# Three V units of batch 0 moved into steps 0 to 2, loads ahead of stores, the last sum and store in halves, and step bodies in another order

## What was changed

V units 1 to 3 of batch 0 (counted from 0) become the extra units of steps 0 to 2, and use the staging buffers of the later batches. SyncE loads the next rows of x, the feed-forward and Wq pieces ahead of stores. The K scaling of batch 0 is written back in PSUM, and the rotation reads it there. The last sum is added and stored in two halves. The calls in the prologue and in the step bodies of all engines stand in another order; in the bodies most shifts of t only rotate the loop. The diff is cut to the units, SyncE's order, TensorE's prologue, the step bodies, the K rotation and the end; the prologue calls of VectorE, ScalarE and GpSimd and the wait counts that follow from the moved units are left out.

```diff
...
-    FIRST, MORE = -3, 5
...
-    prologue = [("L", 0, 0), ("L", 0, 1)] + [(kind, 0, i) for kind in "KTV" for i in range(NB)]
-    at_step = {}
+    FIRST, MORE = -3, 3
...
+    prologue = [("L", 0, 0), ("L", 0, 1)] + [(kind, 0, i) for kind in "KT" for i in range(NB)] + [("V", 0, 0)]
+    at_step = {i - 1: ("V", 0, i) for i in range(1, NB)}
...
                 sp.dma_start(maskf[:, S - P:S], mask).then_inc(mask_in, 16)
             load_x0()
+            load_x(1)
             load_ident()
             load_wq(1)
+            load_mask()
             store_slot(staged[0])
             store_slot(staged[1])
-            load_mask()
+            store_slot(staged[2])
             load_wf(1)
-            load_x(1)
-            store_slot(staged[2])
             store_slot(staged[3])
+            load_wf(0)
             store_slot(staged[4])
             load_kt(1)
-            load_wf(0)
-            store_slot(staged[7])
-            store_slot(staged[5])
-            store_slot(staged[6])
             def store_wkv(i):
                 hi, lo, done = ((wkv[:, 0], wkv[:, 1], (wk_hi_done, wk_lo_done)), (wv0_hi, wv0_lo, (wv_hi_done, wv_lo_done)))[i]
...
                     load_x(b + YR)
             def body(t):
-                store_first_wv(t + 1)
-                load_x_at(t - 7)
+                store_first_wk(t - 1)
+                store_wo(t - 4)
+                load_x_at(t - 6)
+                load_wo(t - 3)
+                load_wq_at(t - 2)
+                load_wk_at(t)
+                store_slot_at(t - 2)
+                store_out_at(t - 4)
+                store_first_wq(t - 1)
+                load_x2(t - 2)
+                store_first_wv(t + 3)
+                load_wv_at(t - 2)
+                load_v_at(t - 1)
+                load_wf_at(t - 2)
                 store_wq_at(t - 4)
-                store_slot_at(t - 4)
-                load_wq_at(t - 4)
-                load_kt_at(t - 3)
-                store_first_wq(t - 2)
-                load_wf_at(t - 4)
-                load_v_at(t - 3)
-                load_wk_at(t - 1)
-                store_wo(t - 5)
-                store_out_at(t - 3)
-                load_wv_at(t - 4)
-                store_first_wk(t - 3)
-                load_wo(t - 4)
-                load_x2(t - 1)
+                load_kt_at(t)
-            store_out(B - 1)
-            sp.wait_ge(y_out, 16 * B)
+            for r in range(2):
+                sp.wait_ge(y_last, r + 1)
+                sp.dma_start(out_rows[B - 1, :, 2 * r:2 * r + 2], y_sb[:, (B - 1) % YR, 2 * r:2 * r + 2]).then_inc(y_out, 16)
+            sp.wait_ge(y_out, 16 * (B + 1))
         @block.tensor
         def _(pe):
...
+                    if n == NH - 1 and j == 1:
+                        mm.then_inc(y_half, 1)
...
             q_proj(3)
             slot(("T", 0, 1), 0)
             q_transposes(1)
+            q_transposes(2)
             slot(("T", 0, 2), 0)
-            q_transposes(2)
             slot(("T", 0, 3), 0)
+            q_transposes(3)
             slot(("V", 0, 0), 0)
-            slot(("V", 0, 1), 0)
-            q_transposes(3)
-            slot(("V", 0, 2), 0)
-            slot(("V", 0, 3), 0)
             def body(t):
-                scores(t + 1, 1)
-                transposes(t - 1, 3)
-                weighted_values(t - 2)
-                scores(t + 1, 0)
-                transposes(t, 0)
-                scores(t + 1, 3)
-                at_unit(q_transposes, t + 5)
-                transposes(t, 1)
-                scores(t + 1, 2)
-                slot_at(t + 1)
-                out_proj(t - 2)
-                transposes(t, 2)
-                at_unit(q_proj, t + 6)
+                at_unit(q_transposes, t + 6)
+                transposes(t + 1, 1)
+                slot_at(t + 2)
+                out_proj(t - 1)
+                transposes(t + 1, 2)
+                at_unit(q_proj, t + 7)
+                scores(t + 3, 1)
+                scores(t + 3, 0)
+                transposes(t + 1, 3)
+                weighted_values(t)
+                scores(t + 3, 3)
+                transposes(t + 2, 0)
+                scores(t + 3, 2)
...
+                k = heads_of(kv0_banks[c]) if b == 0 else k_row[:]
...
-                    rotate(k_a, k_b, k_row[:], ck[:, c], sk[:, c], 0)
-                else:
-                    rotate(k_a, k_b, k_row[:], ck[:, c], sk[:, c], 1)
-                    rotate(k_a, k_b, k_row[:], ck[:, c], sk[:, c], 2).then_inc(k_rope, 1)
+                    rotate(k_a, k_b, k, ck[:, c], sk[:, c], 0)
+                else:
+                    rotate(k_a, k_b, k, ck[:, c], sk[:, c], 1)
+                    rotate(k_a, k_b, k, ck[:, c], sk[:, c], 2).then_inc(k_rope, 1)
...
-                if b == B - 1:
-                    dve.wait_ge(ffn_added, 2 * B)
...
+            def add_last(r):
+                if r == 0:
+                    dve.wait_ge(y_half, 1)
+                    dve.wait_ge(ffn_added, 2 * B)
+                else:
+                    dve.wait_ge(wo_done, NH)
+                y = y_sb[:, (B - 1) % YR, 2 * r:2 * r + 2].rearrange("p j c -> p (j c)")
+                dve.tensor_tensor(y, y, bank_y[r][:], ALU.add).then_inc(y_last, 1)
...
             def body(t):
-                masked_min(t, 1)
-                wf_round_at(t - 1)
-                pT_low(t - 2, 3)
-                act_first_at(t - 3, 1)
-                act_second_at(t - 4, 2)
-                masked_min(t, 0)
                 oT_low(t - 3)
-                add_batch_at(t - 4)
                 masked_min(t, 3)
-                layernorm(t + 4, 0)
+                layernorm(t + 5, 0)
+                wf_exponent_at(t)
                 act_first_at(t - 3, 2)
                 pT_low(t - 1, 0)
-                layernorm(t + 3, 1)
+                at_unit(q_mean_square, t + 4)
+                at_unit(q_low, t + 4)
+                layernorm(t + 4, 1)
+                masked_min(t, 2)
                 act_second_at(t - 3, 0)
-                wf_exponent_at(t)
                 k_mean_square_at(t - 1)
+                k_rotate_at(t - 2, 1)
+                add_batch_at(t - 3)
+                pT_low(t - 1, 1)
+                act_first_at(t - 2, 0)
+                layernorm(t + 3, 2)
+                act_second_at(t - 3, 1)
+                centre_at(t + 1, 1)
+                wf_magic_at(t)
                 centre_at(t + 1, 0)
-                at_unit(q_mean_square, t + 4)
-                layernorm(t + 3, 2)
-                k_rotate_at(t - 2, 0)
-                k_rotate_at(t - 2, 1)
-                at_unit(q_low, t + 4)
-                centre_at(t + 1, 1)
-                masked_min(t, 2)
-                pT_low(t - 1, 1)
-                wf_magic_at(t)
-                act_second_at(t - 3, 1)
-                act_first_at(t - 2, 0)
                 slot_low(at_step.get(t))
                 pT_low(t - 1, 2)
                 inverse(t)
                 at_unit(q_rotate, t + 5)
+                masked_min(t + 1, 1)
+                masked_min(t + 1, 0)
+                act_second_at(t - 3, 2)
+                k_rotate_at(t - 1, 0)
+                pT_low(t - 1, 3)
+                act_first_at(t - 2, 1)
+                wf_round_at(t)
...
-            add_batch(B - 1)
+            add_last(0)
+            add_last(1)
...
         @block.scalar
         def _(act):
...
-                if b == 0 and m > 0:
-                    act.wait_ge(k_rope, m)
-                src = heads_of(kv0_banks[c]) if b == 0 else k_row[:]
+                k = heads_of(kv0_banks[c]) if b == 0 else k_row[:]
...
-                    i = act.activation(k_row[:, h], src[:, h], ACT.Copy, scale=k_rstd[:, h:h + 1])
+                    i = act.activation(k[:, h], k[:, h], ACT.Copy, scale=k_rstd[:, h:h + 1])
...
             def body(t):
+                pT_high(t - 2, 2)
+                softmax_exp(t - 1, 2)
+                k_squares_at(t - 1)
+                wq_high_at(t - 1)
+                gate_square_at(t - 1)
+                gate_tanh_at(t - 2)
+                k_scale_at(t - 2)
+                pT_high(t - 2, 3)
+                at_unit(q_squares, t + 4)
+                oT_high(t - 3)
+                softmax_exp(t, 1)
+                pT_high(t - 1, 0)
+                softmax_exp(t, 0)
+                at_unit(q_high, t + 4)
+                wo_high(t - 2)
                 pT_high(t - 1, 1)
+                softmax_exp(t, 3)
                 slot_high(at_step.get(t))
-                softmax_exp(t, 3)
-                pT_high(t - 1, 2)
-                softmax_exp(t, 2)
-                gate_tanh_at(t - 1)
-                wq_high_at(t)
-                k_squares_at(t)
-                gate_square_at(t)
-                pT_high(t - 1, 3)
-                at_unit(q_squares, t + 5)
-                oT_high(t - 2)
-                k_scale_at(t - 1)
-                wo_high(t - 1)
-                pT_high(t, 0)
-                softmax_exp(t + 1, 1)
-                softmax_exp(t + 1, 0)
```

(151 more changed lines are left out.)

## What the kernel has to compute

```python
xn = (x - mean(x)) / sqrt(var(x) + 1e-5)          # x: [4, 512, 256]
q, k, v = xn @ Wq, xn @ Wk, xn @ Wv               # 32 q heads, 4 kv heads of 128
q, k = rope(rms_norm(q, q_w)), rope(rms_norm(k, k_w))
p = softmax(causal(q @ k.T * 128**-0.5))          # per batch and head, 512 x 512
attn = concat_heads(p @ v) @ Wo
g, u = dot8(xn, w_gating[0]), dot8(xn, w_gating[1])   # operands rounded to fp8, hidden 1024
out = x + attn + dot8(gelu(g) * u, w_linear)
```

## Baseline

| what | value |
|---|---|
| time, median of 3 runs | 1183.92 us (1182.39 to 1184.83) |
| the profiled execution, its time and span | 1182.57 us, 1180.8 us |
| TensorE matmul (PE) busy | 1137.7 us, 96% |
| VectorE (DVE) busy | 1014.6 us, 86% |
| ScalarE (ACT) busy | 939.7 us, 80% |
| GpSimd (POOL) busy | 742.9 us, 63% |
| chain that ended last | PE 72%, DVE 18%, issue 5%, ACT 2%, DMA 1% |

### Profiler output for the unedited kernel

The page is one execution under the profiler, slowest core; times in us unless marked ns, Lnnn a source line. Parts: engine busy times, 40 slices in busy tenths (PEclk is TensorE's granted clock), DMA queues, the critical chain, the costliest instruction groups (busy, mean ns, idle before and its releaser), DMA issues.

```text
span 1180.8 us, 27065 instructions
## 1 busy us (share of the span) xinstructions
PE 1137.7 (96%) x7456; PEld 1015.9 (86%) x7456; DVE 1014.6 (86%) x2814; ACT 939.7 (80%) x3398; POOL 742.9 (63%) x938
## 2 busy tenths in 40 slices
PE   5689999999999999999999999999999999999997
PEld 4578898898888899999888899999988888988886
DVE  5899988878999977787899997888789999899984
ACT  5677888878888878977888887887788887788873
POOL 5788877767776645654666664665566665665641
PEclk9899999999999999999999999999999999999999
DMA  3763534534232142443322142243322212212111
GB/s 114 227 215 104 173 127 140 193 112 144 95 106 93 63 152 68 147 137 108 109 73 99 32 139 81 90 157 104 126 73 79 93 63 99 90 64 72 42 39 36
DMA packets 79361, 126.27 MB, mean 107 GB/s; under 512 B 5840, under 2 KB 49872, under 8 KB 74352
## 3 DMA queue, kind: packets, MB, share of 16 engines
q1 hardware_dynamic: 78176, 122.31, 31.8%
q10 hardware_dynamic: 816, 1.57, 0.4%
q0 software_dynamic: 224, 0.66, 0.2%
HBM read 87.82 MB, written 36.70 MB: 105 GB/s over the span
## 4 chain that ended last, share of the span: by engine, by line
PE 72%; DVE 18%; issue 5%; ACT 2%; DMA 1%; SPq 0%; DVEq 0%; POOL 0%; ACTq 0%
PE bank_t L677 9%; PE bank_q L546 5%; PE bank_o L548 5%; PE bank_o L546 5%; PE bank_o L547 5%; PE bank_q L548 5%; PE bank_q L547 5%; PE bank_s L546 4%; PE bank_s L548 4%; PE bank_s L547 4%; PE bank_y L714 4%; PE bank_y L716 4%; PE bank_y L715 4%; DVE probs L880 3%; PE bank_q L635 3%
## 5 line engine op out<-in xcount | busy, mean ns | idle before, releaser
L1456 POOL TENSOR_SCALAR probs<-probs,inv_sum 128x256 f32<-128x256 f32 (+3 forms) x512 | 288.0, 572 | 225.5 <-DVE inv_sum L889 225.5
L880 DVE CUSTOM_DVE_ANT_0 probs<-bank_s,maskf,q_scale 128x256 f32<-128x256 f32 (+3 forms) x512 | 277.2, 542 | 29.9 <-PE bank_s L659 28.9
L896 DVE TENSOR_TENSOR pT_lo<-bank_t,pT_hi 128x384 fp32r<-128x384 f32 (+2 forms) x512 | 231.1, 452 | 73.4 <-ACT pT_hi L1253 73.2
L1238 ACT ACTIVATE probs<-probs,exp_bias 128x256 f32<-128x256 f32 (+3 forms) x512 | 284.2, 559 | 5.9 <-DVE exp_bias L880 4.1
L1253 ACT ACTIVATE pT_hi<-bank_t 128x384 fp32r<-128x384 f32 (+2 forms) x512 | 208.7, 408 | 57.1 <-PE bank_t L677 57.0
L677 PE MATMUL bank_t<-idf,probs 128*128 128x128 f32 x1280 | 223.8, 273 | 4.2 <-POOL probs L1456 2.5
L1439 POOL TENSOR_TENSOR rope_a<-rope_a,rope_b 128x512 f32<-128x512 f32 x128 | 165.0, 1289 | 51.9 <-DVE rope_b L815 51.6
L1426 POOL TENSOR_TENSOR q_scale<-q_meansq,neg_half 128x4 f32<-128x4 f32 x128 | 131.3, 1026 | 65.2 <-DVE q_meansq L845 64.1
L714 PE MATMUL bank_y<-wo_sb,oT_hi 128*128 128x256 f32 x512 | 158.7, 310 | 4.0 <-DVE oT_lo L903 3.7
L677 PEld LDWEIGHTS bank_t<-idf,probs 128*128 128x128 f32 x1280 | 154.7, 141 | 7.4 <-issue 3.5
L546 PE MATMUL bank_s<-kt_ring,q_hi 128*128 128x256 f32 (+2 forms) x384 | 150.8, 393 | 1.2 <-DVE exp_bias L880 0.7
(11 more groups left out here) (212 smaller groups left out, 2918.8 us busy)
## 6 DMA issues: line engine op xcount, KB each, us to landing
wq_sb<-wq_split SPq DMA_DIRECT2D x24, 1024.0 KB, 5.2
wo_sb<-wo_split SPq DMA_DIRECT2D x96, 256.0 KB, 2.7
wq_split<-wq_sb SPq DMA_DIRECT2D x8, 1024.0 KB, 5.7
wo_split<-wo_sb SPq DMA_DIRECT2D x32, 256.0 KB, 2.2
kt_ring<-kt_split SPq DMA_DIRECT2D x15, 512.0 KB, 3.4
wkv<-wkv_split SPq DMA_DIRECT2D x6, 1024.0 KB, 5.7
v_cur<-v_split SPq DMA_DIRECT2D x15, 384.0 KB, 2.9
wo_raw<-in_wo SPq DMA_DIRECT2D x32, 128.0 KB, 2.4
```

Of the source, the lines that this page charges most:

```text
L880: dve.tensor_tensor_reduce(probs[:, r, tri(i)], bank_s[i % 2][:, 0:w], maskf[:, S - w:S], scale=q_scale[:, q % 2, i, n % 4:n % 4 + 1], sca ...
L896: dve.tensor_tensor(p_blocks(pT_lo, r, i, w), bank_t[i % 2][:, 0:w * P].rearrange("p (j t) -> p j t", t=P), p_blocks(pT_hi, r, i, w).bitca ...
L1238: act.activation(p, p, ACT.Exp, bias=exp_bias[:, n % 2, i:i + 1], scale=-1.0, accum_out=row_sum[:, n % 2, i:i + 1]).then_inc(exp_done[i], 1)
L1456: pool.tensor_scalar(p, p, inv_sum[:, n % 2, i:i + 1], 1.0, ALU.mult, ALU.mult).then_inc(probs_ready[i], 1)
```

## On the chip

The edit hardly moved the run time (+0.13%).

| | before | after |
|---|---|---|
| time, median of 20 runs each | 1183.40 us | 1184.55 us |
| ratio of after to before, 95% interval | | 1.0013 (1.0007 to 1.0019) |
| profiled execution, its time and span | 1182.57 us, 1180.8 us | 1184.06 us, 1182.2 us |

What follows compares the result with a forecast made beforehand. The prediction took TensorE to bound the steady steps and VectorE the start. From 1183.9 us it subtracted 4.0 us at the start and 1.4 us at the end, giving 1178.5 us, with 1171.5 to 1186 in 8 of 10 cases.

Steps and rivals of the forecast that it cites:

- the start: First steps, where VectorE bounds: earlier weight load and fewer V units before the first scores were to save 4.0 us.
- the end: After the last matmul: one add of 0.69 us fewer ahead of a halved last store, 1.4 us saved.
- The steady part: Steady steps, paced by TensorE: same matmuls, order rotated with a few swaps, so no change.
- The row that the step rested on: Profile window 400 to 600 us of the kernel before: TensorE busy the whole 200 us, VectorE 162.69.
- VectorE's idle time: VectorE idle from 40 to 60 us, just before it bounds: 4.94 us, of which 4.0 us were to be won.
- The way to the other side that was named: Steady steps: new order costs 0.06 us in each of 128, 7.7 us, ending at 1186.2 us; slower given 0.14.

## Review

### Why the prediction was wrong

**The forecast was 1178.5 us, faster; it became 1184.55 us, slower by 1.15 us (ratio 1.0013, 1.0007 to 1.0019).** The sum had three terms: the start 4.0 us, the end 1.4 us, the steady steps nothing. The first two came out at the forecast size, and the third is where it failed.

**The steady part, put at no change: wrong, it lost 6.8 us.** The step that failed was that the same matmuls, in an order rotated with a few swaps, would change nothing, since TensorE was busy the whole time from 400 to 600 us. From head 23 to the last head the changed kernel goes from 3.94 us ahead to 2.83 us behind. The main cause is q_lo, on VectorE, for which TensorE's next Q projection waits. In every second head of the feed-forward gate stretches the new orders bring q_meansq, the instruction just ahead of q_lo, into GpSimd's gate multiply: 1.02 us instead of 0.15 us in the head that was looked at, and TensorE's waits for q_lo grew from 4.4 to 7.6 us between 285 and 1160 us. With those two VectorE calls exchanged and nothing else, the changed kernel took 1168.4 us, ratio 0.9877 to the kernel before, and these heads fell from 8.99 to 8.37 us. That shows that q_lo's wait is the cost, and it sizes it: 12.9 us in 21 heads of the changed kernel. The kernel before is 9.0 us longer than the exchanged one in 23 heads, nearly the same ones, so the change added about 3.9 us of this wait. The other 2.9 us lie in seven heads that the exchange left long (heads 33, 66 and 70 by 2.2 us, four others by 0.7 us). In heads 33 and 66 TensorE's transposes wait 1.0 and 0.4 us for pT_lo, another VectorE result, where the kernel before has no such wait; why pT_lo came late there was not taken apart, nor what made the other five.

**The row that the step rested on did not show the steps that lost.** From 400 to 600 us the kernel before runs 3 of its 32 gate multiplies and none of the heads that became longer; heads 38 to 59, which nearly fill that window, took 194.2 us before and 194.3 us after. In the gate stretch ahead of it the kernel before had VectorE busy 109.59 of 115 us and TensorE 113.00 (windows; after the length, busy us and instructions of TensorE matmul, weight load, VectorE, ScalarE, GpSimd):

```profile
285.00:400.00 115.00, 113.00 (x744) 99.86 (x743) 109.59 (x302) 96.60 (x336) 78.59 (x102) 1.00 0.27 89
```

There the kernel before already lost about 0.4 us in every second head to q_lo (8.8 us, against 8.37 us with the two calls exchanged in the changed kernel).

**Neither engine's order is the cause by itself.** GpSimd's new body in the kernel before made no difference to the time (1182.6 us, ratio 1.0001): it lost 7.0 us up to head 23 and won 5.3 us back in the steps, where the gate heads became shorter; VectorE's old body in the changed kernel made it 1198.6 us. With the gate multiply moved ahead of one normalisation, the changed kernel took 1180.6 us. What matters is what VectorE has ahead of q_lo while GpSimd multiplies: act_magic in the kernel before (1.07 us), q_meansq in the changed one (1.02 us), act_magic's second instruction with VectorE's old body (1.14 us).

**The start, 4.0 us: the size was right (3.94 us at head 23), the reason half.** The weight load did come earlier (issued at 42.95 us, from 48.79 us; first conversion at 49.1 us, from 52.7 us) and the first scores started 3.04 us earlier. But with the old bodies on all five engines the first scores came 3.67 us earlier and head 0 ended only 0.06 us earlier; with SyncE's new body added, 0.99 us. The lead lasts only with the new order of the computing engines, which the prediction took for neutral. Nor was VectorE's idle time won, of which the prediction meant to take 4.0 us: from 40 to 60 us it was 4.94 us, and 4.50 us after. And 1.87 of the 3.94 us came between the end of head 0 (2.07 us ahead) and head 23, not ahead of the steps. That the size fits is therefore in part luck.

**The end, 1.4 us: right.** From the last matmul to the end of the span the kernel before took 4.73 us, the changed one 3.35 us: one add of 0.69 us stands there instead of two, and the last store took 2.2 us from issue to landing instead of 2.9 us.

**The way to the other side that was named, 0.06 us in each of 128 steps, had nearly the right size (7.7 us, 6.8 us measured) but not the form:** from head 24 on, 67 of 104 heads have the same length to 0.03 us, and the loss sits in 26.

### What to carry to other kernels

Steady steps can be of several kinds: read each kind before calling the whole unchanged, here the stretches with the feed-forward gate too. Where one engine is busy all the time, a reordering that keeps its work is still not neutral: look for the instruction that releases it (here q_lo), and for what stands just ahead of that one on its own engine. If a short instruction there can be held up by another engine, put the one that is waited for first; here two exchanged calls were worth 16 us. Reordered bodies of several engines are one change, and putting back one of them says little of its share.

### What the runs showed of the hardware

A VectorE instruction that adds a constant to 128x4 numbers took 0.15 to 1.07 us in the changed kernel, and all 38 that took over 0.4 us ended 23 to 33 ns after a GpSimd instruction that was running, 26 of them one of the gate's. q_lo, which reads one of its inputs from PSUM, started 0.18 us into the same multiply and took its usual 0.67 us when it stood first. The Trainium skill's page "SBUF — State Buffer", section "SBUF: two separate sides", says that VectorE and GpSimd share a pair of ports as an exclusive lock, held for a whole instruction, and that the later one is blocked fully. The trace agrees, by those 23 to 33 ns. Not in every overlap was it the one with the later start that waited: in the kernel before, seven such instructions started 0.09 to 0.25 us into a GpSimd normalisation of 128x512 numbers and took their usual 0.16 us, and each of these normalisations ended 484 to 487 ns after them, at 0.73 to 0.89 us long against a median of 0.70 us. The same page's section "Who interferes with whom" names tensor_scalar as an operation that can take the pair; here q_meansq and both act_magic instructions are that operation, and their 0.94 to 1.14 us beside the gate multiply agree too.
